# Mask matmuls of an attention kernel regrouped by TensorE tile shape

**Trace summary.** The page is one execution under the profiler, slowest core; times in us unless marked ns, Lnnn a source line. Parts: engine busy times, 40 slices in busy tenths (PEclk is TensorE's granted clock), DMA queues, the critical chain, the costliest instruction groups (busy, mean ns, idle before and its releaser), DMA issues.

```text
span 268.1 us, 9782 instructions
## 1 busy us (share of the span) xinstructions
PE 245.2 (91%) x3663; PEld 129.2 (48%) x3664; DVE 195.6 (73%) x746; ACT 223.8 (84%) x330; POOL 85.7 (32%) x241
## 2 busy tenths in 40 slices
PE   8359999899999999999999999997998999998980
PEld 4143555546556455464564655644553222223880
DVE  1779579597796977978879779652253777999992
ACT  3267989989999999999999999988864987878685
POOL 8740432425325244162342532512011000000473
PEclk9957999999999999999999999999999999999998
DMA  5303362453626517336155352551300346651045
GB/s 131 84 1 60 62 120 61 84 107 93 117 50 145 105 33 157 78 79 139 42 112 106 90 98 53 124 109 20 71 2 18 75 110 154 149 124 39 19 131 167
DMA packets 58217, 23.60 MB, mean 88 GB/s; under 512 B 42928, under 2 KB 56016, under 8 KB 58192
## 3 DMA queue, kind: packets, MB, share of 16 engines
q1 hardware_dynamic: 57904, 23.24, 39.4%
q10 hardware_dynamic: 288, 0.02, 0.1%
HBM read 5.04 MB, written 2.10 MB: 27 GB/s over the span
## 4 chain that ended last, share of the span: by engine, by line
PE 73%; DVE 8%; ACT 6%; DMA 5%; issue 5%; POOL 2%; ACTq 0%; DVEq 0%; POOLq 0%
PE O L630 10%; PE O L617 10%; PE S L750 8%; PE M L419 5%; DMA qk<-parts 5%; PE S L513 5%; PE S L503 4%; PE M L663 4%; PE S L535 3%; PE M L649 3%; PE S L546 2%; PE S L791 2%; PE S L555 2%; PE O L637 2%; PE S L760 2%
## 5 line engine op out<-in xcount | busy, mean ns | idle before, releaser
L928 ACT ACTIVATE probs_late<-S 128x1024 f32<-128x1024 f32 x64 | 63.4, 1029 | 1.1 <-PE S L535 0.8
L928 ACT ACTIVATE probs_past<-S 128x1024 f32<-128x1024 f32 x64 | 62.4, 1040 | 1.9 <-PE S L503 1.8
L617 PE MATMUL O<-probs_past,values 128*32 128x512 f32 x256 | 34.9, 618 | 1.4 <-ACT o_sb L934 0.7
L1554 POOL TENSOR_TENSOR minus_half_sum<-sum_eps,minus_half 128x40 f32<-128x40 f32 x16 | 4.5, 283 | 73.5 <-DVE estimate L1180 69.7
L1300 DVE TENSOR_TENSOR summed<-M,x_res 128x256 f32<-128x256 f32 x15 | 6.4, 425 | 28.7 <-PE M L663 28.7
L630 PE MATMUL O<-probs_late,mixed 128*32 128x128 f32 x512 | 26.4, 279 | 0.0
L630 PE MATMUL O<-probs_late,values 128*32 128x128 f32 x512 | 25.7, 273 | 0.0
L1429 DVE SCALAR_TENSOR_TENSOR cY<-coup,ratio,Y 128x256 f32<-128x256 f32 x48 | 21.0, 480 | 5.6 <-ACT coup L1028 4.7
L750 PE MATMUL S<-X,cn_w 128*128 128x512 f32 x48 | 25.0, 627 | 0.0
L513 PE MATMUL S<-qk 32*128 32x128 bf16 x512 | 19.0, 219 | 0.3 <-ACT probs_late L928 0.2
L513 PEld LDWEIGHTS S<-qk 32*128 32x128 bf16 x512 | 8.1, 92 | 20.7 <-issue 18.6
(11 more groups left out here) (189 smaller groups left out, 571.9 us busy)
## 6 DMA issues: line engine op xcount, KB each, us to landing
Y<-X SPq DMA_DIRECT2D x48, 128.0 KB, 2.4
xT_in<-in_xT SPq DMA_DIRECT2D x16, 128.0 KB, 2.6
x_res<-in_x SPq DMA_DIRECT2D x16, 128.0 KB, 2.1
out<-result SPq DMA_DIRECT2D x16, 128.0 KB, 1.9
future_in<-in_future SPq DMA_DIRECT2D x1, 256.0 KB, 3.0
qk<-parts SPq DMA_TRANSPOSE x15, 4.9
w_o<-in_w_o SPq DMA_DIRECT2D x2, 64.0 KB, 2.5
cn_w<-in_cn_w SPq DMA_DIRECT2D x2, 64.0 KB, 2.1
```

The costliest lines, as they stand in the source:

```text
L617: mm = pe.matmul(O[32 * g:32 * g + 32, :], values[p][:, 0, g, s, at:at + 32], probs_past[:, s, g, :], start=m == 0, stop=False)
L928: act.activation(dst, S[TILE_BUFFER[n]][:, :, :], ACT.Exp).then_inc(exp_done[n], 1)
```

**Starting point.**

- device time, median of 3 runs: 271.57 us (270.48 to 273.31)
- span of the profiled execution: 268.1 us
- TensorE matmul busy: 245.2 us (91%), 3663 instructions
- TensorE weight loads: 129.2 us (48%), 3664 instructions
- ScalarE busy: 223.8 us (84%)
- VectorE busy: 195.6 us (73%)
- GpSimd busy: 85.7 us (32%)
- busy in 60 to 100 us of the span: TensorE 40.00, ScalarE 38.00, VectorE 31.82 us

**Computes.**

```python
scale = 1.0 / math.sqrt(half)
mask = jnp.tril(jnp.ones((seqlen, seqlen), dtype=bool))[None, None]
a1 = _causal_attn(q1, k1, v1, scale, mask)
a2 = _causal_attn(q2, k2, v2, scale, mask)

def _causal_attn(q, k, v, scale, mask):
    s = jnp.einsum('bhqd,bhkd->bhqk', q, k) * scale
    s = jnp.where(mask, s, jnp.finfo(s.dtype).min)
    p = jax.nn.softmax(s, axis=-1)
    return jnp.einsum('bhqk,bhkd->bhqd', p, v)
```

**Patch.** The late pair now writes both quarters of both tiles in one run of 32x128 tiles. Everything behind that is in 32x32 tiles: the triangles of the tile's own quarters, the first quarters' scores, and the first quarters' triangles. The four 64x64 mask matmuls of 256 columns in a tile become twelve 32x32 ones of 128 columns (sixteen more matmuls in a pair). The first quarters' loop has the heads outside and the blocks inside. The middle mask goes from two matmuls of 64x128 to four of 32x64, the shape of its scores. The stored mask shrinks to a band of three quarters, with the triangle in the middle, which every row group has.

```diff
-MASKS = 2 * 128 + 2 * EDGE + 128
+MASKS = 2 * 128 + 3 * QUARTER
...
+        band16 = masks16[:, 2 * 128:]
...
             def first_quarter(p, n):
 
                 _, s, h = TILES[n]
-                for t in range(T):
-                    of = 1 - t
-                    keys = slice(96, 128) if of == 1 else slice(0, 32)
-                    for j in range(2):
+                for j in range(2):
+                    for t in range(T):
+                        of = 1 - t
+                        keys = slice(96, 128) if of == 1 else slice(0, 32)
                         rows = group_rows(2 * h + j)
                         pe.matmul(S[TILE_BUFFER[n]][keys, j, t * 256:t * 256 + 128], kT[p][rows, of, s, keys],
                                   qT[p][rows, of, :, s, keys], start=True, stop=False, skip_group_check=True)
 
-            def late_mask(n):
+            def triangle(n, j, t, e, quadrant):
 
                 _, _, h = TILES[n]
-                for t in range(T):
-                    for j in range(2):
-                        rows = halves((j + h) % 2)
-                        edge = ident16[rows, rows].rearrange("p (e o n) -> p e o n", e=2, o=1).broadcast_to([EDGE, 2, R, QUARTER])
-                        mm = pe.matmul(S[TILE_BUFFER[n]][halves(1 - t), j, t * 256:(t + 1) * 256], edge16[rows, t, :], edge,
-                                       start=False, stop=True, skip_group_check=True)
+                g = 2 * h + j
+                at = t * 256 + e * 128
+                unit = ident16[group_rows(g), group_rows(g)].rearrange("p (o n) -> p o n", o=1).broadcast_to([QUARTER, R, QUARTER])
+                return pe.matmul(S[TILE_BUFFER[n]][group_rows(quadrant), j, at:at + 128], band16[group_rows(g), QUARTER:2 * QUARTER],
+                                 unit, start=False, stop=True, skip_group_check=True)
+
+            def own_triangles(n):
+
+                for j in range(2):
+                    for t in range(T):
+                        triangle(n, j, t, 1, 0 if t else 3)
+                        triangle(n, j, t, 0, 1 if t else 2)
+
+            def first_triangles(n):
+
+                for j in range(2):
+                    for t in range(T):
+                        mm = triangle(n, j, t, 0, 0 if t else 3)
                 mm.then_inc(scores_done[n], 1)
...
             def middle_mask(n, h):
 
-                for j in range(2):
-                    rows = halves(j)
-                    quarter = ident16[rows, EDGE * j:EDGE * j + QUARTER].rearrange("p (o n) -> p o n", o=1)\
-                        .broadcast_to([EDGE, 2 * R, QUARTER])
-                    mm = pe.matmul(S[TILE_BUFFER[n]][:, j, h * 256:(h + 1) * 256], middle16[rows, :], quarter,
-                                   start=False, stop=True, skip_group_check=True)
+                for t in range(T):
+                    for j in range(2):
+                        rows = group_rows(2 * h + j)
+                        unit = ident16[rows, rows].rearrange("p (o n) -> p o n", o=1).broadcast_to([QUARTER, 2 * R, QUARTER])
+                        mm = pe.matmul(S[TILE_BUFFER[n]][halves(t), j, h * 256:(h + 1) * 256],
+                                       band16[rows, QUARTER * t:QUARTER * t + EDGE], unit,
+                                       start=False, stop=True, skip_group_check=True)
                 return mm
...
                 for m in (n, n + 1):
                     late_quarter(p, m, 0)
                 for m in (n, n + 1):
+                    late_quarter(p, m, 1)
+                for m in (n, n + 1):
+                    own_triangles(m)
+                for m in (n, n + 1):
                     first_quarter(p, m)
                 for m in (n, n + 1):
-                    late_quarter(p, m, 1)
-                for m in (n, n + 1):
-                    late_mask(m)
+                    first_triangles(m)
```

More of the change, by code:

```diff
@@ L141, in block_kernel @@
         future16 = masks16[:, 0:2 * 128].rearrange("p (t n) -> p t n", t=T)
-        edge16 = masks16[:, 2 * 128:2 * 128 + 2 * EDGE].rearrange("p (t n) -> p t n", t=T)
-        middle16 = masks16[:, 2 * 128 + 2 * EDGE:]
+        band16 = masks16[:, 2 * 128:]
         gain_sq = sb("gain_sq", [128, HEADS])
@@ L1641, in constants @@
     triangle = np.triu(np.full((QUARTER, QUARTER), FUTURE, np.float32), 1)
[L1642 to L1646, removed]
+    masks[:, 256 + QUARTER:256 + 2 * QUARTER] = np.tile(triangle, (4, 1))
     place = np.arange(128) // QUARTER
```

**Predicted.** TensorE was taken to set the pace, with ScalarE next; TensorE saves 0.8 us a batch, ScalarE's idle time limits this to 0.4 us in about fifteen batches, 6 us, giving 265.5 us, range 262 to 271.

**Effect.** Run time went down by 1.0%.

The changed kernel takes 269.23 us (267.72 to 272.79, 12 runs), the kernel before 271.64 us in the same runs (270.30 to 274.19). The ratio is 0.990, with a 95% interval of 0.986 to 0.993: 2.8 us less (1.9 to 3.7), where 6 us was forecast. Three of the twelve runs of the changed kernel fell into a slower state of the chip and are left out of the ratio, so it is not the ratio of the two medians. The time lies inside the range of the forecast; the gain is less than half of it.

A forecast was written before the change was run, and what follows sets the result against it.

The forecast's parts named there:

- TensorE's part: Attention stage: TensorE sets the pace at 10.88 us a batch; its sum falls by 0.8 us in a batch.
- a late pair: Attention stage, twice a batch: 0.98 us falls to 0.65 to 0.7, with two runs of tile shapes instead of four.
- a middle half: Attention stage, twice a batch: 0.45 us falls by 0.1; masks stay two rounds of 256 columns, losing a shape change.
- a change of tile shape costs about 0.1 us: TensorE's groups of small matmuls: about 0.1 us in each step was read as the price of changing tile shape.
- the next limit: Attention stage: ScalarE, about half a microsecond behind TensorE, caps the batch's gain at 0.53 us and some hundredths.
- ScalarE's idle time: In front of ScalarE's copy of the turned x1: 0.53 us a batch waiting for TensorE; 0.4 taken as gain.
- The feared other side: Small tiles issue-bound at about 0.02 us each: sixteen more cost 0.2 to 0.3 us a pair, kernel 277 us; slower 0.08.

**Why the prediction was wrong.**

The direction was right, and so was TensorE's part. The forecast had a late pair fall from 0.98 us to 0.65 or 0.7 and a middle half by 0.1: the trace shows 0.68 and 0.34 (0.45 before), 0.8 us a batch together. (The old pair ran in four groups of three shapes, not in four shapes, but the forecast's sum does not rest on that.) With triangles added until TensorE had no wait left, its own sum comes out 0.8 us lower too, 10.08 us in place of 10.88. That a change of tile shape costs about 0.1 us holds too: with the masks in the shape of their scores, the group of scores in front of them takes 0.14 us to the next start instead of 0.24. The Trainium skill (TensorEngine Tiling, Key Properties) says that changing the tiling mode drains TensorE; the trace agrees in that a change costs about 0.1 us, though it does not show the drain itself.

The step that failed is the one on the next limit. The forecast took ScalarE's idle time, 0.53 us a batch, for the room above TensorE, and 0.4 us of it for the gain, 6 us in 15 batches. The batch fell by 0.19 us, from 10.88 to 10.69, and 15 times 0.19 is 2.9 us, near what the kernel gained (2.8 us). That the two agree so well is in part chance: only some ten batches repeat at 10.69 us, and in the runs with other edits the totals do not follow the steady batches. ScalarE's busy time was compared, but not the loop of VectorE, which works 8.8 us on end, hands the heads to TensorE, and waits for their projection. VectorE's share of the span (73%) and its 1.8 us of idle time in a batch before the change hid this: the idle time is the part of the loop that runs on other engines.

**The main cause of the small gain is that loop: it takes 10.69 us after the change, against a batch of 10.88 us before, and only 0.1 us of TensorE's saving lies in it.** Three results show it:
- With the middle masks alone changed a batch took 10.70 us, as with the whole change, and the kernel 0.993 of before. With the late pairs alone, two thirds or more of TensorE's saving, it took 10.84 us, and the kernel was 0.5% slower than before. Only the second middle half lies in the loop.
- Three VectorE operations, moved from in front of the heads into VectorE's idle time behind them, brought the changed kernel's batch to 10.43 us, while the kernel before stayed at 10.88 and the one with the middle masks alone went from 10.70 to 10.67.
- 0.9 us of further TensorE work in each batch of the changed kernel lengthened it by 0.29 us; 0.44 us in the kernel before lengthened it by 0.44.

The loop itself did not stay as it was. In the kernel before, TensorE took the heads 0.21 us later than it could have, so by itself the loop needed 10.67 us, and with the shorter middle half 10.56: an estimate of 0.32 us a batch for the gain. But once TensorE no longer held VectorE up, VectorE's normalising of the queries came to run beside GpSimd's work on the values, and took 0.89 us in place of 0.72. VectorE's part of the loop grew from 8.62 to 8.75 us, which took 0.13 us of the gain back. The lengths of these operations in the traces show this; no run moved the two apart alone.

The feared other side, small tiles bound by issue at 0.02 us each, did not set the time: a group of sixteen triangles takes 0.07 us to the start of the next. Longer runs do cost time, at half that price: 48 more triangles in a row took 0.45 us, 9.4 ns each with its weight load.

A second term was not in the forecast at all, the code that runs once. With the late pairs alone the kernel was 1.4 us slower although its steady batch was 0.04 us shorter, and the 3.9 us that 15 batches of 10.43 us should have gained on the changed kernel did not appear. Ninety-six further matmuls a batch cost 10.3 us in the four batches whose code runs once, and 6.0 us in the twelve of the loop, though there are three times as many there. That such a price exists is shown; how much of it the change itself pays is not. With the late pairs put back to the old form in those four batches alone the kernel was not faster but, by the ratios (0.995 and 0.990, their intervals just overlap), 1.4 us slower than the changed one; what makes the difference is open.

**What to carry to other kernels.**

Before sizing a gain, look for the second longest loop, not for the second busiest engine: follow each engine's wait to its releaser and back round to itself, and add the times on the way, the work of all engines. An engine that waits 1.8 us in a batch can still be 0.2 us from being the limit. Ask too what the faster engine will make run side by side: here 0.13 of the 0.32 us that the loop had to give went to two engines whose work had hardly met before. In a software-pipelined loop, price a change in the steady batches and in the code that runs once separately; extra small instructions are cheap in the first and can be dear in the second.

**What the runs showed of the hardware that was not expected.**

- Sixteen 32x32 matmuls of 128 columns, each with its weight load, leave 0.06 to 0.07 us to the next group's start; of sixty-four in a row the last 48 take 0.45 us, 9.4 ns each.
- TensorE stood up to 2.6 us at a time inside groups of like matmuls where its code ran for the first time, and never in the steady batches.
- VectorE's normalising operation of 128x128 took 0.28 us by itself, and 0.39, 0.48 and 0.52 us when it started 0.15, 0.11 and 0.02 us behind the start of a GpSimd operation of 0.39 us on the values. That GpSimd operation took 0.44 to 0.46 us when it started 0.1 to 0.2 us behind a normalising one.
- The same transposing DMA landed 4.9 us after its issue in steady batches and up to 6.7 us in the first four; the trace shows instruction packets on other queues in the same stretch, but no run tells whether they are the cause.
- A wait of TensorE of 2.3 us, which began in a stretch of 2 us in which it was busy for 0.60, was followed by a granted clock of 0.50 (1.2 GHz) from 32 to 34 us, and a group of eight weighing matmuls took 0.65 us there instead of 0.40.
